# Adaptive-norm attention and 64-expert FFN on one core: banks, table, whole products and a shared product re-placed around the start of the expert loop

## The chip, the cores and the metric

One core of a Trainium2 chip runs the whole program. The metric is the device time of one execution in microseconds (us). An engine is named as in the profile: PE is TensorE, PEld its weight loads, DVE VectorE, ACT ScalarE, POOL GpSimd, SP SyncE (here it only issues DMAs).

## What is computed

Two layers work on 1024 tokens of 128 features. Layer 0 is attention with conditioning, then a mixture of 64 experts; layer 1 is a conditioned low-rank adapter and a quantized FFN. The change lies in the mixture of experts:

```
scores = sigmoid(x @ gate_w.T); sc = scores + gate_bias
# keep 4 of 8 groups of experts, then the best 8 experts of a token
tw = scores[chosen]; tw = tw / tw.sum() * 2.5          # the mixing weights, w_dense[token, expert]
def body(acc, (wg, wu, wdn, cw)):                      # all 64 experts, densely, each 64 wide
    hmid = silu(x @ wg) * (x @ wu)
    return acc + cw[:, None] * (hmid @ wdn)
shared = (silu(x @ Ws_gate) * (x @ Ws_up)) @ Ws_down   # 64 wide
y = y + shared
```

## The kernel before

Tokens lie along the free axis in two halves of 512. Experts go in pairs (two times 64 rows fill the 128 partitions), 32 pairs p; a **unit** r is one pair on one half of the tokens, so there are 64 units, r // 2 is the pair and r % 2 (par) the half. A unit is worked on like this:

- PE multiplies gate and up weights with the tokens. A weight is split in a high and a low part in a narrower format, and so are the tokens; `three_pass` issues three matmuls (128x512) for high*high, high*low, low*high. Six matmuls make a unit's gate and up (`gate_up`).
- ACT takes the silu of gate out of PSUM; DVE multiplies it with up (`product`), then with the unit's mixing weights (`mixed`, L1887), which counts `h_done`.
- The result is split too: ACT copies the high part (`high`, L1165, or `first_high_part`, L1221; `hi_done`), DVE takes the low one (`low_part`, L1880; `lo_done`). PE then multiplies with the down weights in three matmuls (`down`) and accumulates in bank 4 or 5. `whole_down_product` (L816) does the same with the unsplit float32 weights and the unsplit product; no high or low part is made then. That is used for units 0 and 1 and for the last two (`NATIVE = 2`).
- Weights lie in four ring slots j. ACT splits off their high part (`first_high`, L1137, and `split_high`, L1204), POOL the low part (`split_low`, L447, which counts `w_split`); three parts are gate, up, down (128x384), or two (128x256) where the down weights stay whole.

The steady loop covers units 8 to 63, where PE runs three units ahead with gate and up (`LAG = 3`). In front of it an order is written out by hand. While DVE computes the routing (L1826 to L1875, ending in `cw_ready`), PE makes the shared gate and up (128 rows, 64 of each), then gate and up of pairs 0, 1 and 2 (`early_pair`, whose results ACT moves to SBUF at once with L1176 and L1179) and of units 6 and 7. An early pair's gate fills two PSUM banks and its up the next two: `pair_banks` gives 4, 0, 4. ACT's silu and copy of the shared part are L1171 and L1172, POOL's two shared products L461, PE's shared down product L822 (`shared_down`).

After `cw_ready` PE transposes the mixing weights (L860), ACT copies them (L1187), SP stores them to DRAM (L369, L370) and reads them back spread over 64 partitions for each expert (`pair_mix`, L314) from pair 2 on. For pairs 0 and 1 PE spreads them itself (`mixing`, L852) and ACT copies them, also L1187. Then PE runs `first_gate_up(8)`, downs of units 0 and 1, `first_gate_up(9)`, downs 2 to 4, `first_gate_up(10)`, downs 5 to 7, and enters the loop. POOL's queue holds, in order: splits of pairs 0 to 3 (that of pair 1 waits for `route_stage` 1, that of pair 3 for `route_stage` 2), two shared products, splits of pairs 4, 5 and on. ACT's queue holds in this stretch: the early silus and copies, split of pair 4, the copies of L1187, the high parts of units 2 to 6, split of pair 5, the loop.

What bounds PE inside `gate_up` of unit r: its gate waits for the silu of unit r - 2, its up for the product of unit r - 2, since these empty the two banks.

## Time and profile before

| what | value |
|---|---|
| median of 3 runs | 344.2 us (342.59 to 344.55) |
| the profiled execution | 341.48 us |
| its span, first to last instruction | 339.6 us |
| PE busy | 298.5 us (88%) |
| DVE busy | 276.0 us (81%) |
| ACT busy | 199.1 us (59%) |
| POOL busy | 64.4 us (19%) |
| mean granted TensorE clock | 0.925 |

The span is 1.88 us shorter than the execution's own time. Times in the profile count from the span's start. A row of the timeline gives start, duration from the first to the last of its instructions, engine, line, output and inputs, how many there are (x), and in brackets the engine's idle time before it with the instruction that the tool takes for the one waited for. Matmuls are pipelined, so their own durations overlap. Tiles are named by the buffer that they lie in: wsplit holds split weights, BIG the early ups, the weight ring and the mixing weights, qkT the split products, w_qkv the whole down weights.

### The profile page before, as it was taken

The numbers are of one execution on the slowest core, as the hardware profiler recorded it, in microseconds if no ns is written. First come the engines' busy times: TensorE is split into PE (matmuls) and PEld (weight loads), VectorE is DVE, ScalarE is ACT, GpSimd is POOL, SyncE is SP. The second block draws the span as 40 slices with busy tenths as digits, with TensorE's granted clock in tenths as the row PEclk, the third lists the DMA queues.
The fourth block names the chain that finished last, engine by engine and source line by source line (L and its number), as shares of the span: only waits on it lengthen the run. The fifth ranks groups of instructions, "written<-read, shape, count | busy, mean of one in ns | idle before, by whom it ended". The sixth has DMA issues, their size and how long they took to land.

```text
span 339.6 us, 5536 instructions
## 1 busy us (share of the span) xinstructions
PE 298.5 (88%) x1580; PEld 211.3 (62%) x1580; DVE 276.0 (81%) x752; ACT 199.1 (59%) x362; POOL 64.4 (19%) x70
## 2 busy tenths in 40 slices
PE   7895789987799985879979999999999999994386
PEld 4353355544599572666758888888888887531136
DVE  4989856655899679798899999999999998569994
ACT  3332787887462228685566666666666666249731
POOL 6000397000000000042022222222222223000020
PEclk9977899999895575999999999999999999999599
DMA  5700000003700000020799877767777730000002
GB/s 150 190 16 2 0 0 2 3 2 113 230 0 1 2 0 1 24 49 23 196 231 197 176 170 175 180 172 174 174 172 171 176 80 3 0 0 1 0 0 64
DMA packets 34484, 28.17 MB, mean 83 GB/s; under 512 B 20947, under 2 KB 30175, under 8 KB 34336
## 3 DMA queue, kind: packets, MB, share of 16 engines
q1 hardware_dynamic: 34464, 27.93, 34.3%
q8 instruction: 10, 0.16, 0.2%
q14 instruction: 10, 0.08, 0.1%
HBM read 27.13 MB, written 0.79 MB: 82 GB/s over the span
## 4 chain that ended last, share of the span: by engine, by line
PE 53%; DVE 26%; issue 12%; ACT 5%; POOL 2%; DMA 1%; POOLq 1%; DVEq 0%; ACTq 0%
PE PS L769 34%; PE PS L619 3%; DVE pmax L1939 3%; PE PS L606 2%; ACT pexp L1065 2%; PE PS L591 2%; PE PS L956 2%; POOL wsplit L447 2%; PE PS L939 2%; PE PS L569 1%; DMA xt<-in_x_dram 1%; PE PS L727 1%; DVE qkv L1998 1%; DVE nh L1488 1%; DVE bn L1386 1%
## 5 line engine op out<-in xcount | busy, mean ns | idle before, releaser
L769 PE MATMUL PS<-hTs,wsplit 128*128 128x512 f32 x384 | 98.6, 394 | 4.1 <-POOL wsplit L447 2.4
L769 PEld LDWEIGHTS PS<-hTs,wsplit 128*128 128x128 f32 x384 | 71.9, 188 | 22.0 <-POOL wsplit L447 2.8
L447 POOL TENSOR_TENSOR wsplit<-BIG,wsplit 128x384 fp32r<-128x384 f32 (+1 forms) x32 | 32.9, 1029 | 130.1 <-ACT wsplit L1204 97.2
L1158 ACT ACTIVATE SQ<-PS 128x512 f32<-128x512 f32 x58 | 34.7, 598 | 32.8 <-PE PS L769 32.8
L769 PE MATMUL PS<-qkT,wsplit 128*128 128x512 f32 x180 | 51.0, 396 | 0.0
L1802 DVE TENSOR_TENSOR PS<-SQ,PS 128x512 f32<-128x512 f32 x56 | 39.0, 696 | 10.4 <-PE PS L769 8.4
L769 PEld LDWEIGHTS PS<-qkT,wsplit 128*128 128x128 f32 x180 | 33.8, 188 | 7.9
L1880 DVE TENSOR_TENSOR qkT<-PS,qkT 128x512 fp32r<-128x512 f32 x55 | 37.6, 684 | 0.1
L1887 DVE TENSOR_TENSOR PS<-PS,BIG 128x512 f32<-128x512 f32 x54 | 37.3, 690 | 0.0
L1165 ACT ACTIVATE qkT<-PS 128x512 fp32r<-128x512 f32 x55 | 32.9, 598 | 6.2 <-DVE PS L1887 2.6
L1065 ACT ACTIVATE pexp<-PS 128x1024 f32<-128x1024 f32 x32 | 30.7, 1025 | 6.3 <-PE PS L606 5.9
L1538 DVE CAST qkT<-PS 128x512 fp32r<-128x512 f32 x16 | 11.1, 691 | 10.6 <-PE PS L591 9.3
L619 PE MATMUL PS<-pexp,BIG 128*32 128x256 f32 x256 | 17.1, 385 | 0.0
L716 PEld LDWEIGHTS PS<-hcT,BIG 128*128 128x128 f32 x64 | 15.3, 335 | 0.0
L716 PE MATMUL PS<-hcT,BIG 128*128 128x4 f32 x64 | 15.3, 377 | 0.0
L606 PE MATMUL PS<-qkT 32*128 32x256 f32 x128 | 12.2, 328 | 3.3 <-ACT pexp L1065 2.3
L1204 ACT ACTIVATE wsplit<-BIG 128x384 fp32r<-128x384 f32 x28 | 14.5, 517 | 0.5 <-PE PS L769 0.5
L606 PEld LDWEIGHTS PS<-qkT 32*128 32x128 f32 x128 | 7.2, 183 | 11.4 <-ACT pexp L1065 9.0
L928 PE MATMUL PS<-xc,ident 128*128 128x512 f32 x24 | 12.4, 660 | 0.0
L693 PE MATMUL PS<-w_f,ident 128*128 128x512 f32 x16 | 9.2, 729 | 3.6 <-DVE pexp L1646 3.6
L922 PE MATMUL PS<-ident,gmx 128*128 128x128 f32 x5 | 1.8, 354 | 11.4 <-DVE gmx L1954 11.4
L591 PE MATMUL PS<-ident,BIG 128*128 128x128 f32 x64 | 10.4, 285 | 1.2 <-DVE BIG L1529 0.9
(366 smaller groups left out, 485.9 us busy)
## 6 DMA issues: line engine op xcount, KB each, us to landing
BIG<-cw_dram SPq DMA_DIRECT2D x60, 256.0 KB, 4.0
BIG<-in_L_cond_W_dram SPq DMA_DIRECT2D x1, 2048.0 KB, 8.9
BIG<-in_L_ffn_We_gate_dram SPq DMA_DIRECT2D x32, 64.0 KB, 3.3
BIG<-in_L_ffn_We_up_dram SPq DMA_DIRECT2D x32, 64.0 KB, 3.0
BIG<-in_L_ffn_We_down_dram SPq DMA_DIRECT2D x31, 64.0 KB, 2.9
xt<-in_x_dram SPq DMA_DIRECT2D x1, 512.0 KB, 3.9
w_ada<-in_L_cond_w_ada_dram SPq DMA_DIRECT2D x1, 384.0 KB, 3.9
w_f<-in_L_cond_w_f_dram SPq DMA_DIRECT2D x1, 256.0 KB, 4.1
```

The source lines that it names most:

```text
L447: G.tensor_tensor(wsplit[:, j, 0:parts, 1, :], ringw[:, j, 0:parts, :], wsplit[:, j, 0:parts, 0, :].bitcast(F32), ALU.subtract).then_inc(s ...
L591: m = T.transpose(PS[:, qkT_bank(n), g * P:(g + 1) * P], src[:, t, 4 * g:4 * g + 4, :, :].rearrange("p h c d -> p (h c d)"), ident[:, :])
L606: m = T.matmul(PS[:, 2 * (n % 2) + j, kt * S:(kt + 1) * S], qkT[r0:r0 + 32, b % 2, 1, g, kt * P:(kt + 1) * P], qkT[r0:r0 + 32, b % 2, 0, g ...
L619: m = T.matmul(PS[32 * j:32 * j + 32, 5 + grp // 2 % 2, 0:S], vs[:, b * TB + kt, 4 * g + j, :], pexp[:, (2 * grp + j // 2) % 4, (2 * (j % ...
L716: m = T.matmul(PS[:, 3, :].rearrange("p (k b r) -> p k b r", k=4, b=B)[:, k, :, r], w2v[:, k, :, r], hcT[:, :], start=True, stop=True)
L769: m = T.matmul(dst, w[:, cw_, 0:n], x[:, cx, :], start=(start and i == 0), stop=(stop and i == 2), skip_group_check=skip)
L1065: A.activation(pexp[:, n % 4, :], PS[:, 2 * (n % 2):2 * (n % 2) + 2, :].rearrange("p a n -> p (a n)"), ACT.Exp, scale=1.0 / math.sqrt(HD)) ...
L1158: A.activation(sil[0:m, par, :], PS[0:m, par, :], ACT.Silu).then_inc(sem("silu_done"), 1)
L1165: A.activation(hsplit[:, slot, 0, :], unit_home(r, par), ACT.Copy).then_inc(sem("hi_done"), 1)
L1802: V.tensor_tensor(dst, sil[0:m, par, :], PS[0:m, 2 + par, :], ALU.mult).then_inc(sem(done), 1)
L1880: V.tensor_tensor(hsplit[:, slot, 1, :], unit_home(r, par), hsplit[:, slot, 0, :].bitcast(F32), ALU.subtract).then_inc(sem("lo_done"), 1)
L1887: V.tensor_tensor(unit_home(r, par), made_in, ringc[:, j, par * HALF:(par + 1) * HALF], ALU.mult).then_inc(sem("h_done"), 1)
```

## The change

1. **Whole first down products for two pairs**: `NATIVE` becomes 4, so units 0 to 3 use whole down weights; the last two units keep theirs under a new constant `LAST_WHOLE = 2`. Pair 1's split makes two parts instead of three, and the high and low parts of units 2 and 3 go.
2. **Split of pair 5** on ACT (`split_high(3, 1, 2)`, in ring slot 1, so its weights are those of the second turn) moves from behind the high parts of units 2 to 6 to right behind `split_high(2, 0, 2)`, ahead of the copies of the mixing weights; it now waits for `up_mm` 4 instead of a count of downs.
3. **Banks of the early pairs**: gate and up get banks of their own, (4, 6), (2, 0), (4, 6). Pair 1's gate goes to banks 2 and 3 and waits for nothing but its weights; its up goes to 0 and 1 and waits for the shared copy. Units 6 and 7 wait in addition for pair 1's up to be copied (`t_done` 6).
4. **Silu's table early**: ACT evaluates a silu of one column before it waits for the shared gate.
5. **POOL's second shared product** waits for `cw_ready`. PE's second `shared_down` moves from ahead of the transposes to behind `first_gate_up(8)`.

```diff
-    NATIVE = 2
+    NATIVE = 4
+    LAST_WHOLE = 2
...
-        whole_down = w_qkv[:, 0, :]
+        whole_down = w_qkv
...
-            return (4, 0, 4)[p]
+            return ((4, 6), (2, 0), (4, 6))[p]
...
-                pair_weights(sp, j, 2 * j, whole_down if j == 0 else None)
+                pair_weights(sp, j, 2 * j, whole_down[:, j, :] if j < NATIVE // 2 else None)
...
-                split_low(j, j, 2 if j == 0 else 3)
+                split_low(j, j, 2 if j < NATIVE // 2 else 3)
             for q in range(2):
-                pool.wait_ge(sem("t_done"), q + 1)
+                pool.wait_ge(sem("t_done"), 2)
+                if q == 1:
+                    pool.wait_ge(sem("cw_ready"), 1)
                 G.tensor_tensor(hb[0:64, q, :], tb[0:64, q, :], hb[0:64, q, :], ALU.mult).then_inc(sem("shared_done"), 1)
...
             def early_pair(p):
 
-                bank = pair_banks(p)
-                if p == 0:
-                    pe.wait_ge(sem("logits_read"), 1)
-                else:
-                    pe.wait_ge(sem("silu_done"), 2 * p)
-                    pe.wait_ge(sem("t_done"), 2 * p)
+                gate, up = pair_banks(p)
                 pe.wait_ge(sem("w_split"), p + 1)
...
+                for bank, k, free, done in ((gate, 0, "silu_done", "gate_mm"), (up, 1, "t_done", "up_mm")):
+                    if p == 0:
+                        pe.wait_ge(sem("logits_read"), 1)
+                    elif p == 2 or k == 1:
+                        pe.wait_ge(sem(free), 2 * p)
+                    for par in range(2):
+                        x = hTs[:, :, par * HALF:(par + 1) * HALF]
+                        three_pass(PS[:, bank + par, :], wsplit[:, p, k, :, :], x, P, True, True).then_inc(sem(done), 1)
...
             def first_gate_up(r):
 
                 pe.wait_ge(sem("w_split"), r // 2 + 1)
+                if r < AHEAD_UNITS:
+                    pe.wait_ge(sem("t_done"), 6)
...
                 if r < NATIVE:
-                    whole_down_product(r, r % 2, whole_down)
+                    whole_down_product(r, r % 2, whole_down[:, r // 2, :])
...
             pe.wait_ge(sem("silu_done"), EARLY + 2)
-            for par in range(2):
-                shared_down(par)
+            shared_down(0)
...
             first_gate_up(8)
+            shared_down(1)
             first_down(0)
...
-                parts = 2 if j == 0 else 3
+                parts = 2 if j < NATIVE // 2 else 3
...
+            A.activation(table_scratch[:, :], magic_neg[:, :], ACT.Silu)
             act.wait_ge(sem("gate_mm"), 2)
...
-                if isinstance(p, int) and p == 2:
-                    act.wait_ge(sem("up_mm"), NATIVE)
+                if isinstance(p, int) and p < 4:
+                    act.wait_ge(sem("up_mm"), 2 * p - 2)
...
             split_high(2, 0, 2)
+            split_high(3, 1, 2)
             mixing_copy(0, 7, 1, cwT, NE)
...
             for r in range(NATIVE, 7):
                 first_high_part(r)
-            split_high(3, 1, 2)
...
             for r in range(2, 4):
                 first_mixed(r)
-            for r in range(2, 4):
-                first_low(r)
```

In the loops the last iteration's tests use `LAST_WHOLE` in place of `NATIVE`, which leaves them as they were.

## Rows read from the trace of the kernel before

**Rows 1.** The page: PE's busy line, and the granted clock in 40 slices of the span

```profile
PE 298.5 (88%) x1580; PEld 211.3 (62%) x1580; DVE 276.0 (81%) x752; ACT 199.1 (59%) x362; POOL 64.4 (19%) x70
...
PEclk9977899999895575999999999999999999999599
```

**Rows 2.** The chain that ended last, in order of time: start, duration, what

```profile
173.16 115.05 PE PS L769 x495
288.20 1.72 PE PS L816 x4
```

**Rows 3.** Busy time by engine in a stretch inside the loop

```profile
197.00:210.00 13.00, 13.00 (x58) 10.53 (x57) 11.69 (x20) 8.88 (x17) 3.19 (x4) 1.00 0.77 171
```

**Rows 4.** Timeline of PE, 148 to 175 us

```profile
148.69 8.44 PE L769 MATMUL PS<-hTs,wsplit 128*128 128x512 f32 x36 [1.73 <-ACT pexp L1176]
157.06 1.98 PE L822 MATMUL PS<-SQ,ws_down 64*128 64x512 f32 x4
158.97 1.06 PE L860 MATMUL PS<-ident,pexp 128*64 128x128 f32 x8
...
163.96 1.65 PE L769 MATMUL PS<-hTs,wsplit 128*128 128x512 f32 x6
...
168.55 2.25 PE L769 MATMUL PS<-qkT,wsplit 128*128 128x512 f32 x9
173.16 1.65 PE L769 MATMUL PS<-hTs,wsplit 128*128 128x512 f32 x6 [2.35 <-POOL wsplit L447]
```

**Rows 5.** Timeline of POOL, 140 to 173 us

```profile
140.24 0.73 POOL L447 TENSOR_TENSOR wsplit<-BIG,wsplit 128x256 fp32r<-128x256 f32 x1 [25.21 <-DVE u L1704]
...
147.55 1.96 POOL L447 TENSOR_TENSOR wsplit<-BIG,wsplit 128x384 fp32r<-128x384 f32 x2 [6.58 <-DVE qkv L1847]
...
151.58 2.53 POOL L461 TENSOR_TENSOR SQ<-SQ 64x512 f32<-64x512 f32 x2
157.57 1.24 POOL L447 TENSOR_TENSOR wsplit<-BIG,wsplit 128x384 fp32r<-128x384 f32 x1 [3.46 <-ACT wsplit L1204]
171.60 1.50 POOL L447 TENSOR_TENSOR wsplit<-BIG,wsplit 128x384 fp32r<-128x384 f32 x1 [12.79 <-ACT wsplit L1204]
```

**Rows 6.** Timeline of ACT, 144 to 172 us

```profile
144.29 1.28 ACT L1171 ACT_TABLE_LOAD   x1 [0.90 <-PE PS L769]
...
146.63 1.02 ACT L1172 ACTIVATE SQ<-PS 64x1024 f32<-64x1024 f32 x1
...
156.98 0.51 ACT L1204 ACTIVATE wsplit<-BIG 128x384 fp32r<-128x384 f32 x1
159.63 1.07 ACT L1187 ACTIVATE gates<-PS 64x512 f32<-64x512 f32 x2 [2.14 <-PE PS L860]
...
170.48 0.63 ACT L1221 ACTIVATE qkT<-BIG 128x512 fp32r<-128x512 f32 x1 [1.01 <-DVE BIG L1887]
171.01 0.51 ACT L1204 ACTIVATE wsplit<-BIG 128x384 fp32r<-128x384 f32 x1
```

**Rows 7.** Timeline of DVE, 153 to 173 us

```profile
153.39 1.27 DVE L1869 SCALAR_TENSOR_TENSOR qkv<-qkv 128x512 f32<-128x512 f32 x1
...
156.07 0.69 DVE L1875 TENSOR_TENSOR pexp<-qkv,st 128x512 f32<-128x512 f32 x1
...
162.04 0.69 DVE L1887 TENSOR_TENSOR BIG<-BIG 128x512 f32<-128x512 f32 x1 [1.69 <-ACT BIG L1187]
...
169.75 0.69 DVE L1887 TENSOR_TENSOR BIG<-BIG 128x512 f32<-128x512 f32 x1 [0.16 <-DMA BIG<-cw_dram]
...
172.48 0.70 DVE L1802 TENSOR_TENSOR PS<-SQ,PS 128x512 f32<-128x512 f32 x1 [0.23 <-DVE qkT L1880]
```

**Rows 8.** Timeline of SP: issues of DMAs, 150 to 173 us

```profile
150.00 0.43 SPq L305 DMA_DIRECT2D BIG<-in_L_ffn_We_gate_dram  x1
...
160.73 0.32 SPq L369 DMA_DIRECT2D cw_dram<-gates  x1
```

**Rows 9.** DMA issues of 148 to 160 us: count, KB each, median us to landing

```profile
BIG<-in_L_ffn_We_gate_dram SPq DMA_DIRECT2D x3, 64.0 KB, 1.9
```

More of the change, by code:

```diff
@@ L193, in unit_home @@
                 return early_up[:, r, :]
-            if isinstance(r, int) and r >= NE - NATIVE:
+            if isinstance(r, int) and r >= NE - LAST_WHOLE:
                 return early_up[:, par, :]
@@ L796, in early_pair @@
             def early_pair(p):
-                bank = pair_banks(p)
-                if p == 0:
-                    pe.wait_ge(sem("logits_read"), 1)
-                else:
-                    pe.wait_ge(sem("silu_done"), 2 * p)
-                    pe.wait_ge(sem("t_done"), 2 * p)
-                pe.wait_ge(sem("w_split"), p + 1)
-                for par in range(2):
-                    x = hTs[:, :, par * HALF:(par + 1) * HALF]
-                    three_pass(PS[:, bank + par, :], wsplit[:, p, 0, :, :], x, P, True, True).then_inc(sem("gate_mm"), 1)
-                for par in range(2):
-                    x = hTs[:, :, par * HALF:(par + 1) * HALF]
-                    three_pass(PS[:, bank + 2 + par, :], wsplit[:, p, 1, :, :], x, P, True, True)\
-                        .then_inc(sem("up_mm"), 1)
+                gate, up = pair_banks(p)
+                pe.wait_ge(sem("w_split"), p + 1)
+                for bank, k, free, done in ((gate, 0, "silu_done", "gate_mm"), (up, 1, "t_done", "up_mm")):
[6 more added lines that the diff above has]
+                        three_pass(PS[:, bank + par, :], wsplit[:, p, k, :, :], x, P, True, True).then_inc(sem(done), 1)
             def whole_down_product(r, par, w, stop=False):
@@ L841, in _ @@
             pe.wait_ge(sem("silu_done"), EARLY + 2)
-            for par in range(2):
-                shared_down(par)
+            shared_down(0)
             def mixing(n, bank, experts):
@@ L890, in _ @@
                     gate_up(r + LAG + 2, (k + LAG) % 2, (k + LAG) // 2 % WS)
-                if k < STEP - NATIVE:
+                if k < STEP - LAST_WHOLE:
                     down(r + 2, k % 4, k % 2, k // 2 % WS)
@@ L1173, in _ @@
             for p in range(EARLY // 2):
-                bank = pair_banks(p)
+                gate, up = pair_banks(p)
                 act.wait_ge(sem("gate_mm"), 2 * p + 4)
-                A.activation(pair_of(early_silu[:, 2 * p:2 * p + 2, :]), pair_of(PS[:, bank:bank + 2, :]), ACT.Silu)\
+                A.activation(pair_of(early_silu[:, 2 * p:2 * p + 2, :]), pair_of(PS[:, gate:gate + 2, :]), ACT.Silu)\
                     .then_inc(sem("silu_done"), 2)
                 act.wait_ge(sem("up_mm"), 2 * p + 2)
-                A.activation(pair_of(early_up[:, 2 * p:2 * p + 2, :]), pair_of(PS[:, bank + 2:bank + 4, :]), ACT.Copy)\
+                A.activation(pair_of(early_up[:, 2 * p:2 * p + 2, :]), pair_of(PS[:, up:up + 2, :]), ACT.Copy)\
                     .then_inc(sem("t_done"), 2)
@@ L1210, in expert_units @@
                     silu_routed(STEP * it + k, k % 2)
-                    if not (last and k > STEP - NATIVE):
+                    if not (last and k > STEP - LAST_WHOLE):
                         high(STEP * it + k - 1, (k - 1) % 2, (k - 1) % 4)
@@ L1895, in expert_units @@
                     product_routed(r, k % 2)
-                    if not (last and k > STEP - NATIVE):
+                    if not (last and k > STEP - LAST_WHOLE):
                         low_part(r - 1, (k - 1) % 2, (k - 1) % 4)
```

## Prediction, made before the changed kernel ran

> **What bounds the kernel now.** I read the page first: PE is busy 88% of the span and its granted clock stands at 0.9 of 2.4 GHz or more in every slice from 136 us to 314 us [rows 1]. The chain of waits says where PE alone sets the end: from 173.16 us on it is 495 matmuls of L769 in 115.05 us and then four of L816, without a gap, so 0.232 us a matmul in the expert loop, and 0.43 us for a record of L816 (1.72 over four) [rows 2]. A window inside the loop agrees: PE 13.00 us busy of 13, DVE 11.69, ACT 8.88 [rows 3]. Nothing that frees DVE, ACT or POOL there changes the end. What counts is how early PE reaches 173.16 with its queue free, so I read the timeline of PE before that point, and then those of the engines that it waits for.
>
> PE has two large gaps there: 1.73 us before the 36 matmuls of pairs 1 and 2 and units 6 and 7, and 2.35 us before the gate of unit 10 [rows 4]. (PE's nine down matmuls from 168.55 take 9 x 0.232, so by issue it is free at 170.64 and idle 2.52 us until 173.16; the tool models the last matmul's end.)
>
> The second gap is plain. POOL's split of pair 5 runs 171.60 to 173.10 [rows 5], its high part comes from ACT at 171.01, and ACT has that behind the high part of unit 6 at 170.48 [rows 6]. The first gap is misleading. The tool names ACT's silu L1176. But `early_pair(1)` waits for the shared silu and copy, counts of 2, the latter done at 146.63 + 1.02 = 147.65 [rows 6], and for pair 1's split. POOL starts two splits at 147.55 that take 1.96 together, so the first is done at 148.53 [rows 5], and PE starts at 148.69. So POOL ended that gap, and POOL itself waited 6.58 us for the routing (L1847), which nothing here touches.
>
> **The change part by part.** The sum is made for the position of unit 10's up matmuls, because behind them PE runs without a gap.
>
> *Banks and table.* The table load (1.28 us at 144.29 [rows 6]) moves into ACT's 0.90 us of idle time ahead of it and saves ACT about 0.8. Pair 1's gate no longer waits for ACT at all. But ACT was done 0.88 us before POOL. Both edits are therefore worth 0 to PE while POOL's split is last. If the split came free at once, they would be worth up to 0.9.
>
> *Two parts in pair 1's split.* A two-part split took 0.73, a three-part one 1.96 / 2 = 0.98 [rows 5]. POOL is the last before the 36 matmuls, so they start 0.25 earlier: **-0.25**. The added wait of units 6 and 7 for pair 1's copied up costs nothing: 24 matmuls (5.6 us) lie between that pair's gate start and unit 6, and ACT needs 1.0 us for the silu and 1.0 for the copy.
>
> *Second shared down product.* Four records of L822 lie between 157.06 and 158.97, where the transposes start [rows 4]. Two of them are taken from there, 2 x 0.43 = 0.86. The transposes also need `cw_ready`, which L1875 gives at 156.07 + 0.69 = 156.76 [rows 7]. The new time, 158.97 - 0.25 - 0.86 = 157.86, is still 1.1 behind it. So the transposes, and with them ACT's copies (L1187), PE's mixing and unit 8's gate and up, come **1.11 earlier**. The product is paid back behind unit 8, so PE's total is unchanged; what has moved forward is the mixing weights. The store to DRAM is issued at 160.73, just behind ACT's second copy (159.63 + 1.07) [rows 6, 8]; it goes to about 159.6.
>
> *Whole downs of units 2 and 3.* Each costs two records of L816, 0.86, in place of three matmuls, 0.70. Two of them: **+0.33** on PE. DVE loses two low parts and ACT two high parts (0.6 each); DVE's lie in front of its waits for the DMA of the mixing weights, so there they give nothing.
>
> *Split of pair 5.* ACT would do it at about 157.2, right behind pair 4's (156.98 - 0.25, 0.51 long [rows 6]). ACT was idle for 2.14 us there, of which 1.03 remain after the shift of 1.11; 0.5 of it suffices. Its weights were issued from 150.00, the third 1 us later [rows 8], and landed in 1.9 us [rows 9], by 153. POOL then holds the second shared product (1.27) and both splits (1.24 and 1.50 are the longest rows of them [rows 5]): started at 156.76 all are done by 160.8. PE needs pair 4's near 162.85, the shared product at 164.25, pair 5's above 170. SP's loads behind these splits sit behind the mixing DMAs either way.
>
> *What is next behind the gap.* PE's own pace to unit 10's gate: 170.64 - 0.25 + 0.33 = 170.72, instead of 173.16. Its three gate matmuls end at 171.42. Then the up wants DVE's product of unit 8. In the trace this one starts at 172.48 and ends at 173.18 [rows 7], while PE reached the up at 173.16 + 0.70 = 173.86, so it was hidden by 0.68. That product hangs on a chain without slack: the mixed product of unit 6 at 169.75 waits for the DMA [rows 7], and the product follows 2.73 us later behind four DVE operations and a drain of 0.23. By the shift above it ends at 173.18 - 1.11 = 172.07. So PE gets a new wait of 0.65 at unit 10's up, and the up goes from 173.86 to about 172.1. The silu of unit 8, freed of the split ahead of it, follows unit 6's high part (170.48 + 0.63 - 1.11 = 170.0 [rows 6]) and ends near 170.6, in time for the gate.
>
> **Sum.** -0.25 (early start) - 2.52 (gap) + 0.33 (whole products) + 0.65 (new wait) = **-1.8 us**. Behind it PE's queue is as before, and DVE keeps its 10% of air.
>
> *Where DVE and POOL meet.* The routing's L1869 took 1.27 us [rows 7] while POOL's second shared product ran until 151.58 + 2.53 = 154.11 [rows 5]; 154.11 plus a usual 0.6 for this shape is about its end, 154.66. With that product moved, DVE saves 0.6 in the routing. PE doesn't see it, since it gets to the transposes later than `cw_ready` anyway. In its new place the product and two splits lie beside DVE's six first products, of which four read two operands from SBUF. From below this costs DVE nothing: the splits at 157.57 and 171.60 grew to 1.24 and 1.50 [rows 5], and it was POOL that grew. From above all of POOL's 1.27 + 1.24 + 1.50 = 4.0 us block DVE. DVE has 1.69 us of idle before unit 0's mixed product at 162.04 [rows 7], less 1.11 of shift, plus 0.6 from the routing, so 1.2; and about 1.6 more in front of the DMA, from the two low parts and an old wait. Up to 2.8 is covered, 1.2 is not. I take 0, since the rows at the same pair of operations show POOL as the one that waits.
>
> The Trainium skill ("SBUF — State Buffer", "SBUF: two separate sides") says that the port pair shared by DVE and GpSimd is an exclusive lock for the whole instruction, for DVE operations with two SBUF inputs too, and whoever comes first blocks the other. The trace agrees, with L1869 at 1.27 us. By that rule a POOL queue of three instructions in this place can hold DVE up, which is the fourth rival below.
>
> **Rivals.**
> - *PE alone sets the pace* (the mixing DMAs come sooner than by 1.11, or DVE catches up): no new wait, gain 0.25 + 2.52 - 0.33 = 2.4, so 341.8. For it: the queue in front of these DMAs would be as empty as before. Against: the two DMA waits of DVE.
> - *The DMAs don't follow*: they are held by their own rate, unit 6's mixed product stays at 169.75. Product 8 then ends at 173.18, up at 173.2 instead of 173.86, gain 0.7, so 343.5. For it: DMA waits of DVE that have no other cause. Against: their issue hangs on the copies, with engines idle from 157 to 160.
> - *DVE is blocked by POOL*: up to 1.2 of the gain is lost, so 343.6.
> - *Slower: ACT sticks at the early split.* It now stands in front of the copies of the mixing weights. If pair 5's weights landed after about 158.0, all of the above would wait, 1 us for 1 us. The gain is gone at 159.8 and 0.5% lost at 161.5; then 345.9. Against it: they landed in 1.9 us, 4 us ahead.
> - *Nothing happens at the gap*: only if pair 5's split were late by another wait; its new one (`up_mm` 4) is met when pair 1's up is done, near 151.3.
>
> **How the numbers follow.** The profiled execution takes 341.48 us with a span of 339.64; less 1.8 that is 339.7 and 337.9. The median of the runs shown is 344.2, 2.7 above the profiled one, so the forecast there is 342.4. Chances: the likeliest 0.53, PE's own pace 0.14, DMAs that don't follow 0.20, DVE blocked 0.08, slower 0.05. The range spans the cases' 341.8 to 343.6 and 0.7 us each way for the scatter of the three runs: 341.1 to 344.3. 0.5% (about what a measurement of this kernel can tell from no change) is 1.7 us, and the likeliest case lies on that bound: a little over half of it counts as faster, and nearly all of the second; the DMA and the blocked cases count as the same. That gives 0.44 faster, 0.51 the same, 0.05 slower.
>
> **What would show it.** Pair 1's gate starts at about 148.4 and the tool's gap before it is still some 1.5 us. Transposes at 157.9. The store is issued near 159.6. L816 has 12 records instead of 8. No wait for L447 before unit 10's gate, near 170.7, but 0.6 us before its up, ended by L1802. L1869 back at 0.7. From there to the last L816 the same 0.232 a matmul. I am wrong if PE's first gap shrinks by 0.9 (then ACT ended it), if DVE's products after 156 us come in rows over 1 us, or if a new gap shows inside the loop's first iteration.

## The result, and the profile after

The changed kernel takes 340.69 us (median of 10 executions, 338.94 to 342.04), the kernel before in the same measurement 343.71 us (10, 342.59 to 344.57). The ratio is 0.9894, 95% interval 0.9868 to 0.9921: faster by 3.0 us at the medians, where I had forecast 1.8, and just below my range. Two more measurements of the changed kernel, in the experiments below, give 0.9875 and 0.9929. The three, weighted by their intervals, are 0.9905 +- 0.0018, so **3.3 +- 0.6 us**. One timed execution, the one of 344.34 us among six of both_late, fell into a slower state and is left out everywhere below.

The profiled execution takes 339.18 us with a span of 337.4, that is 2.3 us less than that of before. That of before (341.48) lies below all ten timed executions of the same kernel (the lowest is 342.59), and this turns out to matter.

The page of the changed kernel: PE's busy line and the granted clock in 40 slices of the span, to be read against [rows 1].

```profile
PE 301.2 (89%) x1578; PEld 212.0 (63%) x1578; DVE 277.0 (82%) x750; ACT 197.7 (59%) x361; POOL 63.7 (19%) x70
...
PEclk9977899999975656999999999999999999999589
```

The chain that ended last, changed kernel (start, duration, what), to be read against [rows 2]:

```profile
147.20 0.73 POOL wsplit L448
147.98 8.48 PE PS L772 x36
...
159.20 1.95 DMA cw_dram<-gates
...
162.96 5.52 DMA BIG<-cw_dram
...
171.23 0.71 DVE PS L1804
171.98 114.34 PE PS L772 x492
286.32 1.72 PE PS L815 x4
```

The loop's matmuls still take 0.232 us each (114.34 / 492), and what releases them is no longer POOL's split but DVE's product of unit 8, behind the DMA of the mixing weights. Lines have moved: L769 is now L772, L822 is L821, L816 is L815, L447 is L448, L1802 is L1804, L1812 is L1814, L1887 is L1889.

The timeline of PE, changed kernel, against [rows 4] (in brackets the idle time before, and whom the tool takes for the one waited for):

```profile
142.20 1.65 PE L772 MATMUL PS<-hTs,ws_split 128*128 128x512 f32 x6
...
147.98 8.48 PE L772 MATMUL PS<-hTs,wsplit 128*128 128x512 f32 x36 [1.38 <-POOL wsplit L448]
156.38 1.12 PE L821 MATMUL PS<-SQ,ws_down 64*128 64x512 f32 x2
157.44 1.06 PE L860 MATMUL PS<-ident,pexp 128*64 128x128 f32 x8
...
169.59 1.25 PE L772 MATMUL PS<-qkT,wsplit 128*128 128x512 f32 x3
170.69 0.86 PE L772 MATMUL PS<-hTs,wsplit 128*128 128x512 f32 x3
171.98 0.97 PE L772 MATMUL PS<-hTs,wsplit 128*128 128x512 f32 x3 [0.44 <-DVE PS L1804]
```

The shared gate's six matmuls (ws_split) start at 142.20 here and at 142.57 in the trace of before. Nothing ahead of them was changed, so 0.37 us of every shift belongs to the two executions and not to the change. Against that point the 36 matmuls come 0.34 us sooner (forecast 0.25), the transposes 1.16 (1.11), unit 10's gate stands at 170.69 with no gap before it, and its up at 171.98 (against the shared gate again): 1.51 sooner than the 173.86 of before, where I had 1.76.

### The profile page after: what moved, and what is told of

It reads as the page before. It is cut to its first block, busy times and chain, and to the rows that moved or that the text cites. A ratio compares the mean times of both kernels' runs of the same rounds, so it can differ in the third digit from the quotient of the medians.

```text
span 337.4 us, 5552 instructions
## 1 busy us (share of the span) xinstructions
PE 301.2 (89%) x1578; PEld 212.0 (63%) x1578; DVE 277.0 (82%) x750; ACT 197.7 (59%) x361; POOL 63.7 (19%) x70
## 4 chain that ended last, share of the span: by engine, by line
PE 55%; DVE 26%; issue 7%; ACT 6%; DMA 3%; POOLq 1%; SPq 0%; POOL 0%; DVEq 0%; ACTq 0%
PE PS L772 36%; PE PS L622 3%; DVE pmax L1939 3%; PE PS L609 2%; ACT pexp L1066 2%; PE PS L594 2%; PE PS L957 2%; DMA BIG<-cw_dram 2%; PE PS L940 2%; PE PS L572 1%; DMA xt<-in_x_dram 1%; ACT SQ L1088 1%; DVE qkv L1998 1%; DVE nh L1490 1%; DVE bn L1388 1%
## 5 line engine op out<-in xcount | busy, mean ns | idle before, releaser
L772 PE MATMUL PS<-hTs,wsplit 128*128 128x512 f32 x384 | 98.8, 394 | 1.8 <-POOL wsplit L448 1.4
L772 PEld LDWEIGHTS PS<-hTs,wsplit 128*128 128x128 f32 x384 | 71.9, 188 | 19.8 <-POOL wsplit L448 1.8
L448 POOL TENSOR_TENSOR wsplit<-BIG,wsplit 128x384 fp32r<-128x384 f32 (+1 forms) x32 | 31.9, 998 | 125.9 <-ACT wsplit L1206 92.7
L772 PE MATMUL PS<-qkT,wsplit 128*128 128x512 f32 x174 | 50.0, 398 | 0.0
L1804 DVE TENSOR_TENSOR PS<-SQ,PS 128x512 f32<-128x512 f32 x56 | 38.9, 695 | 9.0 <-PE PS L772 8.0
L772 PEld LDWEIGHTS PS<-qkT,wsplit 128*128 128x128 f32 x174 | 32.7, 188 | 8.0 <-issue 0.5
L1889 DVE TENSOR_TENSOR PS<-PS,BIG 128x512 f32<-128x512 f32 x54 | 37.3, 690 | 0.0
L929 PE MATMUL PS<-xc,ident 128*128 128x512 f32 x24 | 13.6, 714 | 0.0
```

Source lines behind the costliest of these rows:

```text
L448: G.tensor_tensor(wsplit[:, j, 0:parts, 1, :], ringw[:, j, 0:parts, :], wsplit[:, j, 0:parts, 0, :].bitcast(F32), ALU.subtract).then_inc(s ...
L772: m = T.matmul(dst, w[:, cw_, 0:n], x[:, cx, :], start=(start and i == 0), stop=(stop and i == 2), skip_group_check=skip)
L1804: V.tensor_tensor(dst, sil[0:m, par, :], PS[0:m, 2 + par, :], ALU.mult).then_inc(sem(done), 1)
L1889: V.tensor_tensor(unit_home(r, par), made_in, ringc[:, j, par * HALF:(par + 1) * HALF], ALU.mult).then_inc(sem("h_done"), 1)
```

## The experiments

To compare traces I cut the span at two points: **the head** up to the start of the shared gate, **the middle** from there to the start of the loop's last four whole-product records, **the tail** from there to the end. In the trace of before the middle is 288.20 - 142.57 = 145.63 us, in the changed one 286.32 - 142.20 = 144.12. All edits act in the middle. Three traces of the changed kernel have a middle of 144.12, 143.89 and 143.71, so a difference of 0.4 us between two single traces can be scatter. Ratios are to the kernel before in the same measurement.

### First four: what each part is worth

**copy_before** is the kernel before, unchanged. **late_split** is the changed kernel with pair 5's split where it was. **shared_back** is the changed kernel with part 5 undone. **banks_back** is the changed kernel with parts 3 and 4 undone, that is the old banks and waits of the early pairs and no early table.

```diff
 # late_split, against the changed kernel
             split_high(2, 0, 2)
-            split_high(3, 1, 2)
...
             for r in range(NATIVE, 7):
                 first_high_part(r)
+            split_high(3, 1, 2)
 # shared_back, against the changed kernel
                 pool.wait_ge(sem("t_done"), 2)
-                if q == 1:
-                    pool.wait_ge(sem("cw_ready"), 1)
...
             shared_down(0)
+            shared_down(1)
...
             first_gate_up(8)
-            shared_down(1)
```

> The kernel before, once more under another name. The changed kernel gained 1.1% in the timed runs (ratio 0.9894), but only 2.3 us (0.7%) between the two profiled executions, of which 1.5 us lie between 142 us and unit 10's up matmuls. Theory one: the rest is what the granted clock does from one execution to the next ahead of the change (90 to 136 us) and in the tail; then this copy's ratio is 1.000 within 0.3%, its executions show spans that follow their mean granted clock, and its profile has the same gap of about 2.4 us before unit 10's gate. Rival: the gap costs clock in most executions and the profiled one before was a lucky one; then this profile shows a granted clock below full somewhere from 142 to 286 us and a span over 341.

> The changed kernel with pair 5's split on ACT back behind the high parts. Theory one: the split follows unit 6's high part (169.9), POOL ends it near 171.5, so unit 10's gate starts near 171.6 and its up near 172.3 to 172.6 instead of 171.98; 0.4 to 0.7 us of the gain go, ratio to the kernel before about 0.991. Rival (the gap costs more than its length, through the clock): over 1.5 us go, ratio 0.994 or more.

> The changed kernel with both of POOL's shared products right behind the split of pair 3 and both of PE's shared down products ahead of the transposes, as before. Theory one: transposes 0.86 later, so the mixing weights' DMA, unit 6's mixed product and unit 10's up come some 0.7 to 0.9 us later than in the changed kernel (171.98): ratio about 0.992. The routing's scalar_tensor_tensor is back at 1.27 us, and DVE's second first product waits for two POOL splits alone, about 2 us instead of 3. Rival (that product's new place costs what the earlier transposes bring): no difference, ratio 0.989.

> The changed kernel with banks 4, 0, 4 and the silu table loaded where it was. Theory one: POOL's split of pair 1 is the last before the 36 matmuls (147.93 in the changed kernel), ACT's shared copy would be done at about 147.3, so nothing moves: ratio 0.989, the gap before the 36 matmuls unchanged at 1.4 us. Rival (ACT ended the gap in the kernel before): the 36 matmuls start 0.3 to 0.9 us later, ratio 0.991 to 0.992.

Measured:

| kernel | ratio (95%) | median, us | middle, us |
|---|---|---|---|
| copy_before | 1.0019 (0.9994 to 1.0045) | 344.08 | 147.04 |
| late_split | 0.9931 (0.9902 to 0.9959) | 339.96 | 144.37 |
| shared_back | 0.9951 (0.9927 to 0.9976) | 340.82 | 144.67 |
| banks_back | 0.9935 (0.9908 to 0.9963) | 340.75 | 144.12 |

The banks and the early table show no worth in the trace: without them the middle is 144.12, inside the changed kernel's 143.71 to 144.12, and PE waits for the same instruction. The timed ratio, 0.9935, is above both its forecast (0.989) and its rival's (0.991 to 0.992), but its interval overlaps that of the changed kernel. The timeline of PE, banks_back:

```profile
147.85 8.42 PE L772 MATMUL PS<-hTs,wsplit 128*128 128x512 f32 x36 [1.48 <-POOL wsplit L448]
```

Undoing the early split costs 0.25 us against the first trace of the changed kernel (0.46 against the mean of its three), and part of the gap comes back (0.71 us before unit 10's gate); its ratio lies between its forecast (0.991) and its rival's (0.994) and settles nothing. Undoing part 5 costs 0.55 (0.76), in two waits. First late_split, then shared_back, each its timeline of PE:

```profile
174.71 1.63 PE L772 MATMUL PS<-hTs,wsplit 128*128 128x512 f32 x6 [0.71 <-POOL wsplit L448]
```

```profile
171.30 0.94 PE L770 MATMUL PS<-hTs,wsplit 128*128 128x512 f32 x3 [0.55 <-ACT SQ L1157]
172.79 0.97 PE L770 MATMUL PS<-hTs,wsplit 128*128 128x512 f32 x3 [0.56 <-DVE PS L1802]
```

The surprise is the unchanged copy: its middle is 1.4 us longer than in the trace of before. The chain of copy_before, and its windows of one microsecond from the end of the gap (busy share and count of PE, PEld, DVE, ACT, POOL, then the granted clock, DMA share, GB/s):

```profile
175.70 116.59 PE PS L769 x495
292.29 1.72 PE PS L816 x4
```

```profile
176.00:177.00 1.00, 1.00 (x4) 0.77 (x3) 1.00 (x3) 0.00 (x0) 0.00 (x0) 0.54 0.97 217
...
178.00:179.00 1.00, 1.00 (x4) 0.71 (x4) 0.95 (x2) 0.00 (x0) 0.00 (x0) 0.50 1.07 238
...
180.00:181.00 1.00, 1.00 (x6) 0.81 (x5) 0.33 (x1) 1.00 (x3) 0.77 (x1) 1.00 1.24 236
```

The same 495 matmuls take 116.59 us instead of 115.05. Right behind the idle stretch before unit 10's gate the granted clock stands at half, which is 1.2 GHz of 2.4, for about 3 us: four matmuls are under way in a microsecond where it is six at full clock, and the first six (175.70 to 178.11) take 0.40 us each instead of 0.232. So the gap that the change closes can cost more than its own length, but not in every execution.

### Second: does the gap cost clock?

**gap_filled** is the kernel before with two products by a zero tile put into the gap (they add zero to bank 4, where the down products accumulate, and change nothing there); it removes the idleness and not the wait. **whole_and_split** is the changed kernel with parts 3, 4 and 5 undone. **both_late** goes further than the change: both shared products behind unit 8's gate and up on PE, and on POOL both without the wait for `cw_ready`. **copy_after** is the changed kernel, unchanged.

```diff
 # gap_filled, against the kernel before
+    FILL = 2
...
+            for _ in range(FILL):
+                T.matmul(PS[:, 4, :], ident[:, :], zero[:, :].to_broadcast([P, HALF]), start=False, stop=False,
+                         skip_group_check=True)
             first_gate_up(10)
 # both_late, against the changed kernel
                 pool.wait_ge(sem("t_done"), 2)
-                if q == 1:
-                    pool.wait_ge(sem("cw_ready"), 1)
...
-            pe.wait_ge(sem("silu_done"), EARLY + 2)
-            shared_down(0)
...
             first_gate_up(8)
-            shared_down(1)
+            pe.wait_ge(sem("silu_done"), EARLY + 2)
+            for par in range(2):
+                shared_down(par)
```

> The changed kernel once more under another name, beside the others of this call. In the copy of the kernel before the gap of 2.2 us ahead of unit 10's gate was followed by some 3 us at a granted clock of 0.5 (176 to 180 us), and its 495 loop matmuls took 116.59 us instead of 115.05: 1.5 us that the profiled execution before didn't pay. Theory one as it stands now: the change is worth 1.5 us of schedule plus 1.5 us in those executions of the kernel before in which the gap costs clock, so the ratio here is between 0.991 and 0.995 and the profile shows full clock from 142 to 286 us. Rival: 0.9894 was the change's own, then it comes back within 0.002.

> The kernel before, with two float32 matmuls of the identity with zeros (adding zero to bank 4, 4 x 0.43 = 1.7 us of PE) in the 2.5 us gap ahead of unit 10's gate. Nothing else moves. If the gap costs clock in many executions, filling it gives some of 1.5 us back: ratio 0.996 to 0.999, and the profile shows 115.0 us for the loop's matmuls. If it seldom does: 1.000 within 0.3%.

> Parts 1 and 2 alone: whole first down products for two pairs and pair 5's split ahead; banks, table, and the shared products as before. Theory one: the gap is gone, unit 10's up waits for unit 8's product; against the changed kernel the transposes come 0.9 later and unit 10's up 0.8 to 0.9 (as in the kernel with the shared products back, 0.9951), so that ratio again, within 0.003.

> The changed kernel with both shared down products behind unit 8's gate and up, and POOL's two shared products together behind the split of pair 3. The transposes start right behind unit 7 if the routing is ready, 0.7 to 0.9 us earlier than in the changed kernel; the mixing weights' DMA follows, and PE's own pace (gate of unit 10 near 170.7 on the changed kernel's scale) becomes the bound. Theory one: 0.3 to 0.6 us faster than the changed kernel. Rival (DVE, blocked by POOL's splits after the routing, can't deliver unit 0's mixed product in time): no faster.

Measured:

| kernel | ratio (95%) | median, us | middle, us |
|---|---|---|---|
| copy_after | 0.9875 (0.9830 to 0.9919) | 339.77 | 143.89 |
| gap_filled | 0.9964 (0.9931 to 0.9996) | 343.18 | 145.43 |
| whole_and_split | 0.9934 (0.9907 to 0.9961) | 341.71 | 144.93 |
| both_late | 0.9854 (0.9807 to 0.9900) | 339.10 | 143.36 |

In gap_filled unit 10's gate comes no sooner, as it should be, and the idle time before it is down to 0.41 us. The timeline of PE, gap_filled:

```profile
173.39 1.89 PE L881 MATMUL PS<-zero,ident 128*128 128x512 f32 x4
175.69 1.65 PE L772 MATMUL PS<-hTs,wsplit 128*128 128x512 f32 x6 [0.41 <-POOL wsplit L450]
```

By its ratio the useless work has made the kernel 1.2 us faster, with an interval that nearly reaches 1; 0.36 us of that lies in the tail (see below), and the same with three products (0.9983, below) doesn't confirm it. copy_after came back at its rival's value (0.9894 within 0.002) and not at my 0.991 to 0.995. The trace of both_late has no wait at unit 10 at all, since its transposes start sooner and DVE is held less; its middle is the shortest of all. The timeline of PE, both_late:

```profile
157.35 1.03 PE L856 MATMUL PS<-ident,pexp 128*64 128x128 f32 x8
...
170.33 1.25 PE L770 MATMUL PS<-qkT,wsplit 128*128 128x512 f32 x3
171.43 1.54 PE L770 MATMUL PS<-hTs,wsplit 128*128 128x512 f32 x6
```

So both_late beats the kernel before. Against the three traces of the changed kernel its middle is 0.4 to 0.8 us shorter; in timed executions of the same measurement (0.9854 against 0.9875) the two can't be told apart.

### Third: four more traces of the kernel before

**look_1** to **look_4** are the kernel before, unchanged, for one profiled execution each.

> The kernel before, profiled again; four such looks together count how often the gap ahead of unit 10's gate is followed by a lower granted clock. So far one of two profiled executions of it shows that (115.05 and 116.59 us for the same 495 loop matmuls), and filling the gap gave 0.4% (0.9964) in the timed runs. If the drop is what the timed runs have on top of the schedule, most of the four show about 116.6 us.

> As the look before it. Rival to the drop: at most one of the four shows it, and the rest of the timed gain lies in what comes ahead of 142 us or behind 288 us.

> As the looks before it; the stretch ahead of the shared gate (142.57 us in the first profile, 145.25 in the copy) is read too: it should vary from look to look, since nothing in it differs.

> As the looks before it. With all six profiled executions the mean cost of the gap comes out: six times 2.2 to 2.5 us of idle PE, and 1.5 us more in each that shows the drop.

| trace of the kernel before | time, us | gap before unit 10's gate | shared gate starts | middle | clock behind the gap |
|---|---|---|---|---|---|
| the first one | 341.48 | 2.35 | 142.57 | 145.63 | full |
| copy_before | 345.55 | 2.19 | 145.25 | 147.04 | half for 3 us |
| look_1 | 343.04 | 2.00 | 144.44 | 145.33 | full |
| look_2 | 341.29 | 2.22 | 142.43 | 145.51 | full |
| look_3 | 342.94 | 2.23 | 144.05 | 145.53 | full |
| look_4 | 342.67 | 2.37 | 142.09 | 147.24 | half for 3 us |

Two of six show the drop, and only one of the four new ones, as the rival of look_2 had it. In both the six matmuls of unit 10's gate and up are stretched from 1.65 us to 2.61 (copy_before) and 2.80 (look_4); look_2 has the same gap and none of it. In all 18 traces of this document the clock is full from 139 to 309 us but for these two stretches, which both begin within 0.5 us of the gap's end: this ties the drop to the gap, more than the count does. The timeline of PE and the chain, first look_4 and then look_2:

```profile
172.73 2.80 PE L769 MATMUL PS<-hTs,wsplit 128*128 128x512 f32 x6 [2.37 <-POOL wsplit L447]
...
172.73 116.60 PE PS L769 x495
```

```profile
172.89 1.66 PE L769 MATMUL PS<-hTs,wsplit 128*128 128x512 f32 x6 [2.22 <-POOL wsplit L447]
...
172.89 115.05 PE PS L769 x495
```

A drop costs 1.54 us (116.59 - 115.05), so the gap costs about 2/6 x 1.54 = 0.5 us in the mean beyond its length; with two of six this is a rough number. The table shows something else as well: the head, with identical code, ends anywhere between 142.09 and 145.25 us. My forecast was tied to one execution, and it was one with a short head and no drop.

### Fourth: one part alone, the gap put back, the gap filled further

**part5_alone** is the kernel before with part 5 only. **gap_in_after** is the changed kernel with a wait of PE ahead of unit 10's gate, for a mixed product of DVE that comes late enough to restore position and gap. **gap_filled_3** is gap_filled with three products. **copy_after_2** is the changed kernel.

```diff
 # gap_in_after, against the changed kernel
+            pe.wait_ge(sem("h_done"), 9)
             first_gate_up(10)
```

> The changed kernel with one wait added: PE waits for unit 8's mixed product before unit 10's gate. That opens a gap of about 2.5 us there again (170.7 to 173.2 on the changed kernel's scale), and unit 10's up goes from 171.98 to about 173.9, 0.1 to 0.4 us later than in the kernel before. If the change acts only through that position and that gap, its ratio is 1.000 within 0.3%, though all its edits are in place. If 1 us or more of the gain lies elsewhere, the ratio stays at or under 0.997. The profile may show the clock drop behind the gap (116.6 us for 495 loop matmuls) or not (115.05); two of six looks at the kernel before showed it.

> The kernel before with the shared products alone moved (POOL's second behind the routing, PE's second shared down behind unit 8's gate and up). Transposes 0.86 earlier, the mixing DMA and unit 6's mixed product 0.7 to 0.9 earlier, so its high part, pair 5's split and unit 10's gate too: the gap shrinks to about 1.6 us. Ratio 0.997 to 0.998, or to 0.995 if a gap of that length no longer costs clock.

> The kernel before with three zero matmuls (2.6 us) in the gap instead of two: PE stays busy up to unit 10's gate, which comes 0 to 0.1 us later. If what the gap costs beyond its length is the clock drop of 1.5 us in a third of executions, 0.998; if in most of them, 0.996, as with two.

> The changed kernel once more, on the chip and beside the runs of the other three. Schedule (1.5 us) plus the drop in a third of executions (0.5) would be 0.994; the two measurements so far gave 0.9894 and 0.9875, the kernel with the banks back 0.9935. Pooled they are 0.991. A ratio of 0.991 again leaves about 1 us that is neither; 0.994 closes the sum.

Measured:

| kernel | ratio (95%) | median, us | middle, us |
|---|---|---|---|
| gap_in_after | 0.9976 (0.9956 to 0.9996) | 342.82 | 145.69 |
| part5_alone | 0.9939 (0.9911 to 0.9968) | 341.68 | 144.78 |
| gap_filled_3 | 0.9983 (0.9959 to 1.0008) | 343.07 | 145.84 |
| copy_after_2 | 0.9929 (0.9901 to 0.9957) | 341.30 | 143.71 |

With the gap put back nearly all of the gain is gone (0.8 +- 0.7 us are left, of which 0.36 in the tail), though every edit of the change is in place. The timeline of PE and the chain, gap_in_after:

```profile
174.50 1.64 PE L772 MATMUL PS<-hTs,wsplit 128*128 128x512 f32 x6 [2.01 <-DVE PS L1890]
...
174.50 115.03 PE PS L772 x495
```

The whole change therefore acts through this one place. Part 5 alone brings about half in the trace (0.72 of 1.59 us) and 2.1 +- 1.0 of 3.3 in the timed executions, more than I had expected (0.995 to 0.998): the gap is 1.10 us instead of 2.35, since the mixing weights, ACT's copies and hence pair 5's split all come sooner. The timeline of PE, part5_alone:

```profile
171.68 1.66 PE L771 MATMUL PS<-hTs,wsplit 128*128 128x512 f32 x6 [1.10 <-POOL wsplit L447]
```

The third product of gap_filled_3 fills too far: the zero products leave no idle time, but the gate starts 0.4 us later than in gap_filled (172.94 - 142.13 = 30.81 us behind the shared gate, against 175.69 - 145.30 = 30.39). Its ratio is the one expected for a drop in a third of the executions (0.998) and not in most (0.996), but its interval excludes neither, nor no gain at all. copy_after_2 (0.9929) falls between its two forecasts (0.991 and 0.994) and settles nothing. The timeline of PE, gap_filled_3:

```profile
170.21 2.75 PE L881 MATMUL PS<-zero,ident 128*128 128x512 f32 x6
```

No drop of the clock shows in the one trace of gap_in_after, with a gap of 2.01 us, nor in any of the eleven traces whose gap before this gate is at most 1.1 us.

## Where the time went

Four traces of before without the drop (the first one and look_1 to look_3) have a middle of 145.33 to 145.63, mean 145.50; three of the changed kernel have 144.12, 143.89 and 143.71, mean 143.91. **The order of work gives 1.6 us**, forecast 1.8. **The clock behind the gap** gives some 0.5 in the mean. **The tail** gives 0.36: it is 51.44 +- 0.03 us in all six traces of before and in shared_back, whole_and_split and both_late, and 51.08 +- 0.03 in the other nine. It goes by kernel and not by execution, and it lies behind DVE's last result. What sets it is not shown, but two things go with it without exception. The nine runs with the short tail have one instruction more in POOL's queue (the wait for `cw_ready`, or the filling of the zero tile in gap_filled and gap_filled_3), and their pages count 11 packets of the instruction queue q14 inside the span, the other nine 10. First before, then changed kernel, from section 3 of the page:

```profile
q14 instruction: 10, 0.08, 0.1%
```

```profile
q14 instruction: 11, 0.09, 0.1%
```

That points to the fetching of code and not to the order of work, but no run isolates it. The three terms make 2.5 us, where 3.3 +- 0.6 was measured.

To see whether the rest is only the scatter of the heads, I used that each timed execution has its own mean granted clock. A least-squares fit over the 198 timed executions of the three measurements (one constant for each measurement, one for each kernel, and one slope for the clock) gives -128 +- 18 us per 1.0 of mean clock, and takes the scatter of one execution from 1.11 to 0.78 us. What it gives at equal clock stands here beside the sum of middle and tail from the traces, both as gain over the kernel before:

| kernel | middle | tail | sum | timed, at equal clock |
|---|---|---|---|---|
| changed (two measurements) | 1.59 | 0.36 | 1.95 | 2.8 +- 0.5 |
| both_late | 2.14 | 0 | 2.14 | 3.0 +- 0.8 |
| banks_back | 1.38 | 0.36 | 1.74 | 2.3 +- 0.5 |
| late_split | 1.13 | 0.36 | 1.49 | 1.9 +- 0.6 |
| part5_alone | 0.72 | 0.36 | 1.08 | 1.9 +- 0.6 |
| shared_back | 0.83 | 0 | 0.83 | 1.2 +- 0.5 |
| whole_and_split | 0.57 | 0 | 0.57 | 1.0 +- 0.6 |
| gap_filled | 0.07 | 0.36 | 0.43 | 0.3 +- 0.5 |
| gap_in_after | -0.19 | 0.36 | 0.17 | 0.3 +- 0.5 |
| gap_filled_3 | -0.34 | 0.36 | 0.02 | 0.3 +- 0.5 |

The order is nearly the same in both columns, and six of ten agree within their interval. The changed kernel, both_late, banks_back and part5_alone gain 0.6 to 0.9 more than their traces account for; over all ten the timed gain is 0.5 larger in the mean. Part of that is the drop, which the slope takes out only in part: about 3 us at half clock lower the mean clock of 343 us by 0.0044, and at -128 us per 1.0 that stands for 0.6 of the 1.54 us. About 1 us of each drop is left, by this estimate 0.3 us in the mean of the kernel before, and with it only the changed kernel lies outside its interval, by 0.6 +- 0.5 us. At equal clock both filled kernels and gap_in_after are where the kernel before is, within 0.3 +- 0.5: what filling the gap gave in the ratios of timed executions (0.7 us in the mean of both) is more than half gone, though 0.3 of the drop (by the estimate above) and 0.36 of the tail should still show. So the 0.5 us of the drop rests on two traces of six, and the timed executions neither confirm nor exclude it. What the last 0.6 us is stays open.

## Why the prediction was right or wrong

**The early start, -0.25.** 0.34 measured, by the same instruction: POOL's two-part split took 0.73 (147.20 in the chain above). *Banks and table, 0*: right by the trace of banks_back; its timed executions are too scattered to say.

**The gap, -2.52.** Gone, as forecast, with the early split and part 5 together. Without the early split 0.71 (late_split) or 1.10 us (part5_alone) are left of it; without part 5 there is 0.55 before the gate and 0.56 before the up (shared_back). This is the step that failed, by its size: I costed the gap at its length, read from a single trace in which the clock stayed full behind it. In two traces of six it did not, and the matmuls behind it paid another 1.54 us. Some 0.5 us of the missing gain is this, with the uncertainty of two cases in six; the rest of what is missing had no term at all (below).

**Whole products, +0.33, and the moved shared product, 0 in PE's total.** From unit 8's gate (162.43) to unit 10's (170.69) PE needs 8.26 us without a gap; I had 6.68 (163.96 to 170.64 in [rows 4]) + 0.86 + 0.33 = 7.87. The rows say where the 0.39 more sit, with one of the kernel before beside them. Timeline of PE, first changed kernel, then before:

```profile
162.43 1.66 PE L772 MATMUL PS<-hTs,wsplit 128*128 128x512 f32 x6
164.02 1.12 PE L821 MATMUL PS<-SQ,ws_down 64*128 64x512 f32 x2
165.07 1.98 PE L815 MATMUL PS<-BIG,w_qkv 128*128 128x512 f32 x4
166.49 1.95 PE L772 MATMUL PS<-hTs,wsplit 128*128 128x512 f32 x6
168.28 1.88 PE L815 MATMUL PS<-BIG,w_qkv 128*128 128x512 f32 x4
```

```profile
166.77 1.95 PE L769 MATMUL PS<-hTs,wsplit 128*128 128x512 f32 x6
```

From unit 9's gate to unit 10's it is 170.69 - 166.49 = 4.20, against 170.64 - 166.77 = 3.87 before: the whole products cost 0.33, as forecast. From unit 8's gate to unit 9's it is 4.06 against 2.81: the shared product, put in between them, costs 1.25 and not 0.86. In all seven traces with two of its records in that place this stretch is 4.05 to 4.07, and in those of shared_back and whole_and_split, which have none there, it is 2.81. So "PE's total is unchanged" was wrong by 0.39. Why two records cost 1.25 there was not isolated. It moved the gate and not the up, which waited for DVE anyway.

**The new wait, +0.65.** It is there, at unit 10's up, by the instruction named. The tool gives it as 0.44 us (its matmul ends are modelled); by issue it is 171.98 - 170.69 - 3 x 0.232 = 0.59. It is not a fixed size: in copy_after it is 0.38 by issue, and in copy_after_2 the tool shows no wait and the six matmuls take 0.2 longer than in the loop's later rows. Against the shared gate the transposes and the store (159.20, was 160.73) come sooner by 1.16 each, but unit 6's mixed product only by 0.88 (168.50 against 169.75), because it waits for its DMA by 0.48 us where it had waited 0.16. The timeline of DVE, changed kernel, against [rows 7]:

```profile
153.04 0.69 DVE L1871 SCALAR_TENSOR_TENSOR qkv<-qkv 128x512 f32<-128x512 f32 x1
...
155.75 4.27 DVE L1814 TENSOR_TENSOR BIG<-pexp,BIG 128x512 f32<-128x512 f32 x2
...
162.34 0.68 DVE L1889 TENSOR_TENSOR BIG<-BIG 128x512 f32<-128x512 f32 x1
...
168.50 0.69 DVE L1889 TENSOR_TENSOR BIG<-BIG 128x512 f32<-128x512 f32 x1 [0.48 <-DMA BIG<-cw_dram]
...
171.23 0.70 DVE L1804 TENSOR_TENSOR PS<-SQ,PS 128x512 f32<-128x512 f32 x1 [0.23 <-DVE qkT L1882]
```

**Where DVE and POOL meet, 0.** Half right. The routing's scalar_tensor_tensor is back at 0.69 us, as forecast. But I took POOL to be the one that waits in the new place, and it was DVE: its two first products take 4.27 us from 155.75, where two such rows take 1.28. POOL at that time, changed kernel, against [rows 5]:

```profile
151.24 1.29 POOL L464 TENSOR_TENSOR SQ<-SQ 64x512 f32<-64x512 f32 x1
155.98 1.58 POOL L464 TENSOR_TENSOR SQ<-SQ 64x512 f32<-64x512 f32 x1 [3.45 <-DVE pexp L1877]
157.52 1.94 POOL L448 TENSOR_TENSOR wsplit<-BIG,wsplit 128x384 fp32r<-128x384 f32 x2
```

Three instructions back to back until 159.46; DVE's second product comes out behind the last. 4.27 - 1.28 = 3.0 us of DVE are lost, of the 4.0 that I had as the upper bound. The forecast held because of the cover that I had reckoned at 2.8: the mixed product of unit 0 starts at 162.34 and not near 160.5, and the two removed low parts and the wait for the DMA take that in before 168.50. So the term was wrong and its effect on PE was nothing in this trace, on cover that it used up to 0.48 us. It was wrong by the prediction's own sign, products after 156 us in rows over 1 us. In copy_after_2 hardly any cover is left: unit 6's mixed product shows no wait for a DMA there. Who waits depends on who comes first: in whole_and_split POOL's split comes just behind the start of DVE's second product, and there DVE's pair takes 1.29 and the split 1.51 (two took 1.94 above), which is the case that I had read from the kernel before. With POOL's product and one split in the way DVE's pair takes 3.32 (late_split and part5_alone). In shared_back, without POOL's product in this place, the pair takes 2.11, and in both_late 2.10; both_late has no wait at unit 10, and I think that this is why, but I did not isolate it. The timeline of DVE, both_late:

```profile
157.12 2.10 DVE L1812 TENSOR_TENSOR BIG<-pexp,BIG 128x512 f32<-128x512 f32 x2
```

The Trainium skill ("SBUF — State Buffer", "SBUF: two separate sides") says that of the two engines at the shared port pair the one that starts first has it for the whole instruction and the other fully blocks. The trace agrees for each instruction; that a waiting DVE product loses three in a row, 3.0 us, goes beyond what that section says.

**ACT's early split.** It does not stick: the two high parts run from 156.31 and the copies of the mixing weights start with the transposes. The timeline of ACT, changed kernel, against [rows 6]:

```profile
156.31 0.93 ACT L1206 ACTIVATE wsplit<-BIG 128x384 fp32r<-128x384 f32 x2
158.10 1.07 ACT L1189 ACTIVATE gates<-PS 64x512 f32<-64x512 f32 x2 [0.87 <-PE PS L860]
```

**Of the rivals**, PE's own pace (2.4) is what both_late runs at in its trace, without a wait at unit 10, and there it is worth 2.1; the changed kernel doesn't reach it. DMAs that don't follow: they followed by 0.9 of 1.1. DVE blocked (third in the list, which the prediction calls the fourth): it was, under cover.

**The forecast as a whole** named the mechanism and its place, and its sum (1.8) came within 0.2 of what the order of work gives (1.6). That the sum came so near has luck in it: the shared product's 0.39 fell where PE waited anyway, and DVE's 3.0 where there was cover. The gain was too small by what it had no term for: the clock behind the gap (some 0.5), the tail (0.36, unexplained), and about 0.8 that is open (0.6 by the fit at equal clock).

The time itself, 342.4 forecast and 340.69 measured, missed by 1.7 us, and only 1.2 of that is gain. The other 0.5 is the start of the sum: I took 344.2, the median of three runs, and ten runs of the same kernel give 343.71. From there the same sum gives 341.9, and the same range would just have held 340.69. The range was too narrow for a like reason: 0.7 us each way for scatter, with one trace as the base, when the head of the same kernel moves by 3 us.

## What to carry to other kernels

An idle stretch of TensorE ahead of a long dense one can be worth more than its length (in two of seven traces here it was): look at the granted clock right behind it, and in several traces, since one may not show the drop. When a POOL instruction is moved, count the run of POOL instructions that forms in the new place, because DVE can lose the whole run and not one instruction; then look for the cover, and book it as used. When a product is moved to another place in PE's queue, price it from rows of that place: 1.25 us here, not 0.86. And put a gap back by a wait (as gap_in_after does) to see in one kernel how much of a change acts through it.

## What the runs showed of the hardware that I had not expected

- Behind gaps of 2.19 and 2.37 us the granted clock stood at 1.2 GHz for about 3 us of full PE work, 1.54 us lost; behind gaps of 2.00 to 2.35 us in five other traces (four of before, and gap_in_after) it stayed at 2.4 GHz. The Trainium skill ("TensorE: Matmul & The Clock Gate", "Part 1: The HAM clock gate (the "warmup" mystery)") says that how long the clock takes to rise differs from run to run of one kernel; these traces show the like for its fall.
- DVE's product took 3.0 us more while three POOL instructions ran in a row, in all three traces of the changed kernel (4.26 to 4.27 us for the pair); with POOL's two splits alone the pair took 2.10 (both_late).
- The early table load costs its 1.28 us and nothing behind it: the activation that follows starts 0.01 us after its end. The Trainium skill ("ScalarE: Activation LUTs", "What ACT_TABLE_LOAD costs") adds a drain of about 1.38 us; here it does not show, and the measurement decides. The timeline of ACT, changed kernel:

```profile
142.43 0.60 ACT L1154 ACTIVATE qkv<-PS 128x512 f32<-128x512 f32 x1 [0.53 <-PE PS L765]
143.05 1.28 ACT L1171 ACT_TABLE_LOAD   x1
144.34 0.20 ACT L1171 ACTIVATE table_scratch<-magic_neg 128x1 f32<-128x1 f32 x1
```
